# Counting softmax denominators with wide products, hoisting the gate's x half, and pairing the value products of an attention stage

## The edit

Three things are changed. The denominators are made by four products of 512 columns with a 128x32 stationary matrix of ones, one to each group of 32 partitions; ScalarE copies them to y, a new side item "den" turns them by four transposes, and VectorE copies one column in 32 to denoms. The gate's part from x is made in the prologue, four one-column products for each chunk of x, and kept in SBUF. The values' products of two key tiles are issued one after the other at even tiles, and none at odd ones. With that the side items "xr", "turn" and "rest", the division, the gate, the mix, the normalisation and the store come two to four key tiles later. The declarations of three semaphores are left out below.

```diff
@@ -713,6 +713,7 @@
...
         logits = sb("logits", [P, QT])
+        gate_x_logits = sb("gate_x_logits", [P, NT])
         beta = sb("beta", [P, QT])
@@ -758,7 +762,8 @@
...
         SECOND_QUERIES = (6, 8, 12, 14)
-        COUNT_AT, XR_AT, DIVIDE_AT, GATE_AT, TURN_AT, MIX_AT, REST_AT, NORM_AT, STORE_AT = 4, 5, 6, 7, 7, 10, 11, 16, 18
+        COUNT_AT, XR_AT, DIVIDE_AT, GATE_AT, TURN_AT, MIX_AT, REST_AT, NORM_AT, STORE_AT = 4, 9, 8, 9, 9, 12, 13, 18, 20
+        DEN_AT = 7
         QUERY_AT = (19, 21, 23, 25)
@@ -771,7 +776,7 @@
...
 
-        den_cols, part_cols, gate_x_cols = slice(0, 16), slice(16, 32), slice(32, 36)
+        part_cols = slice(0, 16)
 
@@ -786,6 +791,7 @@
...
                     put(t, (kind, c - 1))
+                order[DEN_AT].append(("den", c - 1))
             if c + 2 < NC:
@@ -817,11 +823,11 @@
...
 
-        ON_SIDES = ("query", "first", "score", "xr", "turn", "rest")
+        ON_SIDES = ("query", "first", "score", "den", "xr", "turn", "rest")
         sequence = [item for item in first_order() if item[0] in ON_SIDES]
...
             sequence += [item for items in side_order(c) for item in items if item[0] in ON_SIDES]
-        sequence += [(kind, NC - 1) for kind in ("xr", "turn", "rest")]
+        sequence += [(kind, NC - 1) for kind in ("den", "xr", "turn", "rest")]
         number_of = {item: number for number, item in enumerate(sequence)}
@@ -989,6 +995,13 @@
...
 
+                def copy_counts(c):
+
+                    act.wait_ge(counted, c + 1)
+                    at_least(act, y_out, 16 * c)
+                    act.activation(y[:, :, :].rearrange("p t d -> p (t d)"), bank(ROW_BANK), ACT.Copy)\
+                        .then_inc(counts_read, 1)
+
                 def gate(c):
@@ -1027,11 +1040,14 @@
...
                                         maximum(item)
+                                if c > 0 and t == COUNT_AT + 1:
+                                    copy_counts(c - 1)
                                 if c > 0 and t == GATE_AT:
...
                 copy_sums(NC - 1)
+                copy_counts(NC - 1)
                 gate(NC - 1)
@@ -1057,6 +1073,11 @@
...
                     mm.then_inc(values_done, 1)
+                    for t in range(QT):
+                        at = QT * kc + t
+                        mm = nc.tensor.matmul(bank(ROW_BANK)[:, at:at + 1], XT(kc)[:, t * P:(t + 1) * P],
+                                              gate_x[:, 0:1], start=True, stop=True)
+                    mm.then_inc(gate_x_done, 1)
 
@@ -1064,6 +1085,7 @@
...
                     at_least(pe, gate_parts_read, c - 1)
+                    pe.wait_ge(gate_x_read, 1)
                     for h in range(HEADS):
@@ -1092,6 +1114,10 @@
...
                                               K[0:96, h, kc * CHUNK:(kc + 1) * CHUNK], start=True, stop=True)
+                    if kind == "den":
+                        pe.wait_ge(counts_read, item[1] + 1)
+                        for t in range(QT):
+                            mm = nc.tensor.transpose(dst[:, t * D:(t + 1) * D], y[:, t, :], ident[:, :])
                     if kind == "xr":
@@ -1148,25 +1174,19 @@
...
                     total = E_sum if c < NC - 1 else E_pair[:, 0, :]
-                    for t in range(QT):
-                        for h in range(HEADS):
-                            at = den_cols.start + HEADS * t + h
-                            mm = nc.tensor.matmul(bank(ROW_BANK)[:, at:at + 1],
-                                                  total[:, h * CHUNK + t * P:h * CHUNK + (t + 1) * P],
-                                                  ones[:, 0:1], start=True, stop=True)
+                    for h in range(HEADS):
+                        mm = nc.tensor.matmul(bank(ROW_BANK)[h * C:(h + 1) * C, :], ones[:, :],
+                                              total[:, h * CHUNK:(h + 1) * CHUNK], start=True, stop=True)
                     mm.then_inc(counted, 1)
...
                     pe.wait_ge(sums_read, c + 1)
+                    pe.wait_ge(counts_read, c + 1)
                     for t in range(QT):
                         at = part_cols.start + HEADS * t
-                        nc.tensor.matmul(bank(ROW_BANK)[:, at:at + HEADS], att_sums[:, t * P:(t + 1) * P],
-                                         gate_att[:, :], start=True, stop=True)
-                    for t in range(QT):
-                        at = gate_x_cols.start + t
-                        mm = nc.tensor.matmul(bank(ROW_BANK)[:, at:at + 1], XT(c)[:, t * P:(t + 1) * P],
-                                              gate_x[:, 0:1], start=True, stop=True)
+                        mm = nc.tensor.matmul(bank(ROW_BANK)[:, at:at + HEADS], att_sums[:, t * P:(t + 1) * P],
+                                              gate_att[:, :], start=True, stop=True)
                     mm.then_inc(gate_parts_done, 1)
@@ -1186,19 +1206,21 @@
...
                         score(c, t, 3)
-                        if t > 0:
-                            sum_values(c, t - 1)
-                        elif c > 0:
-                            sum_values(c - 1, NT - 1)
+                        if t % 2 == 0 and (c > 0 or t > 0):
+                            for before in (2, 1):
+                                sum_values(c if t > 0 else c - 1, (t - before) % NT)
                         sides(items[3:5])
...
                             count(c - 1)
+                        if c > 0 and t == DEN_AT:
                             gate_parts(c - 1)
                         sides(items[5:])
-                sum_values(NC - 1, NT - 1)
+                for t in (NT - 2, NT - 1):
+                    sum_values(NC - 1, t)
+                count(NC - 1)
+                side(("den", NC - 1))
+                gate_parts(NC - 1)
                 side(("xr", NC - 1))
-                count(NC - 1)
-                gate_parts(NC - 1)
                 side(("turn", NC - 1))
@@ -1219,6 +1241,9 @@
...
                         .then_inc(values_ready, 1)
+                    if kc == KC - 1:
+                        dve.wait_ge(gate_x_done, KC)
+                        nc.vector.tensor_copy(gate_x_logits[:, :], bank(ROW_BANK)[:, 0:NT]).then_inc(gate_x_read, 1)
 
@@ -1280,6 +1305,9 @@
...
                             row_maxima(0, t, number, first_maxima[:, t, :, :])
+                    if kind == "den":
+                        nc.vector.tensor_copy(denoms[:, :], src.rearrange("p (g c) -> p g c", c=C)[:, :, 0])\
+                            .then_inc(side_read, 1)
                     if kind == "xr":
@@ -1319,16 +1347,15 @@
...
                     den = bank(ROW_BANK)
-                    dve.wait_ge(counted, c + 1)
+                    dve.wait_ge(side_read, number_of["den", c] + 1)
                     dve.wait_ge(gate_parts_done, c + 1)
-                    chain.link(nc.vector.tensor_copy(denoms[:, :], den[:, den_cols]))
                     chain.link(nc.vector.scalar_tensor_tensor(denoms[:, :], denoms[:, :], 0.0, denoms[:, :],
...
                         logits[:, :], logit_parts[:, :].rearrange("p (t h) -> p t h", h=HEADS), AX.X, ALU.add))
-                    nc.vector.tensor_tensor(logits[:, :], logits[:, :], den[:, gate_x_cols], ALU.add)\
+                    nc.vector.tensor_tensor(logits[:, :], logits[:, :], gate_x_logits[:, QT * c:QT * (c + 1)], ALU.add)\
                         .then_inc(gate_parts_read, 1)
@@ -1408,9 +1435,9 @@
...
                 add_last(NT - 1)
-                sides([("xr", NC - 1)])
+                sides([("den", NC - 1)])
                 divide(NC - 1)
-                sides([("turn", NC - 1)])
+                sides([("xr", NC - 1), ("turn", NC - 1)])
                 mix(NC - 1)
```

More of the change, by code:

```diff
@@ L744, in graph_kernel @@
         gate_parts_read = sem("gate_parts_read")
+        gate_x_done = sem("gate_x_done")
+        gate_x_read = sem("gate_x_read")
+        counts_read = sem("counts_read")
         part2_chain = sem("part2_chain")
```

## The program it belongs to

```python
def _transformer_conv(x, adj, Wq, bq, Wk, bk, Wv, bv, Ws, bs, Wb):   # H = 4 heads, C = 32
    q = (x @ Wq + bq).reshape(n, H, C)
    k = (x @ Wk + bk).reshape(n, H, C)
    v = (x @ Wv + bv).reshape(n, H, C)
    attn = jnp.einsum('nhc,mhc->hnm', q, k) / np.float32(np.sqrt(C))
    mask = adj == 0.0
    neg = jnp.where(mask[None], -jnp.inf, attn)
    m = jnp.max(neg, axis=-1, keepdims=True)
    all_inf = jnp.isneginf(m)
    e = jnp.where(mask[None], 0.0, jnp.exp(neg - jnp.where(all_inf, 0.0, m)))
    denom = jnp.sum(e, axis=-1, keepdims=True)
    alpha = e / jnp.where(denom == 0.0, 1.0, denom)
    out = jnp.einsum('hnm,mhc->hnc', alpha, v)
    out = jnp.transpose(out, (1, 2, 0)).reshape(n, C * H)
    x_r = x @ Ws + bs
    beta = jax.nn.sigmoid(jnp.concatenate([out, x_r, out - x_r], axis=-1) @ Wb)
    return beta * x_r + (1.0 - beta) * out
```

## Baseline

| what | before |
|---|---|
| median of three runs | 3002.82 us |
| the profiled execution's own time | 3006.88 us |
| its span | 3005.1 us |
| busy over the span: PE / DVE / ACT / POOL | 95% / 83% / 57% / 53% |
| 1700 to 1880 us (most of the prologue): PE / DVE busy of 180 us, granted clock | 144.49 / 159.22 us, 0.77 |
| 1880 to 2780 us (six chunks): waits of PE for ACT's exponentials, for DVE's maxima | 12.5 us, 11.9 us |
| the same stretch: waits of POOL for an accumulating DMA, for mask_q | 104.3 us, 86.8 us |
| E_sum<-E_pair, issue to landing, median | 7.3 us |
| its share of the chain of waits that ended last | 13% |

### Profiler output for the unedited kernel

One profiled execution on the slowest core, in us unless ns is written; L12 is line 12 of the kernel. 1 busy time (PEld: TensorE's weight loads), 2 busy tenths in 40 slices (PEclk: granted clock), 3 DMA queues, 4 the chain that ended last, 5 costly groups with the idle time before them and its releaser, 6 DMA issues. The chain is left out here.

```text
span 3005.1 us, 38374 instructions
## 1 busy us (share of the span) xinstructions
PE 2846.2 (95%) x12864; PEld 1857.3 (62%) x12864; DVE 2487.9 (83%) x3691; ACT 1719.4 (57%) x1869; POOL 1602.7 (53%) x999
## 2 busy tenths in 40 slices
PE   8999999999999999989998788999999999999998
PEld 6778777877887776767886444444444444444433
DVE  6898887888888886878898897978687868787967
ACT  5676676666666665656665314545454545555554
POOL 3455554556564452435554304767676767676720
PEclk9999999999999999999999778999999999999998
DMA  9999999899997886868998446989898989898951
GB/s 378 348 353 330 340 353 325 329 344 351 339 356 270 313 326 230 291 213 325 358 364 293 147 130 185 240 220 237 217 237 214 233 203 242 217 230 218 229 120 43
DMA packets 173868, 803.23 MB, mean 267 GB/s; under 512 B 18288, under 2 KB 24176, under 8 KB 108144
## 3 DMA queue, kind: packets, MB, share of 16 engines
q1 hardware_dynamic: 139296, 681.63, 64.0%
q0 software_dynamic: 32256, 117.45, 19.6%
q10 hardware_dynamic: 2128, 1.78, 0.2%
HBM read 674.96 MB, written 2.10 MB: 225 GB/s over the span
## 5 line engine op out<-in xcount | busy, mean ns | idle before, releaser
L576 DVE TENSOR_TENSOR adj_lo<-raw,adj_hi 128x2048 fp32r<-128x2048 f32 x512 | 1201.8, 2368 | 232.8 <-ACT adj_hi L377 227.2
L377 ACT ACTIVATE adj_hi<-raw 128x2048 fp32r<-128x2048 f32 x512 | 978.8, 1916 | 478.2 <-DMA raw<-adj_t_dram 315.3
L1022 ACT ACTIVATE E<-psum 128x512 f32<-128x512 f32 x1024 | 577.2, 596 | 539.1 <-PE psum L1126 463.6
L927 POOL TENSOR_TENSOR E_pair<-E 128x1024 f32<-128x1024 f32 x224 | 576.6, 2585 | 221.7 <-ACT E L1022 130.7
L1261 DVE CUSTOM_DVE_ANT_0 masked<-psum,mask_q 128x512 bf16<-128x512 f32 x896 | 569.5, 684 | 83.0 <-PE psum L1093 80.4
L457 PE MATMUL psum<-adj_hi,x_hi 128*128 128x512 f32 x2048 | 589.0, 410 | 33.3 <-POOL x_lo L340 15.8
L1126 PE MATMUL psum<-Q,K 98*128 98x512 f32 x1024 | 577.2, 597 | 0.0
L464 PE MATMUL psum<-adj_lo,x_hi 128*128 128x512 f32 x2048 | 556.8, 394 | 17.2 <-DVE adj_lo L576 17.2
L460 PE MATMUL psum<-adj_hi,x_lo 128*128 128x512 f32 x2048 | 557.7, 395 | 1.9 <-issue 1.9
L457 PEld LDWEIGHTS psum<-adj_hi,x_hi 128*128 128x128 f32 x2048 | 387.8, 192 | 143.3 <-issue 44.0
L464 PEld LDWEIGHTS psum<-adj_lo,x_hi 128*128 128x128 f32 x2048 | 386.7, 190 | 107.8 <-DVE adj_lo L576 26.7
(11 more groups left out here) (153 smaller groups left out, 2128.2 us busy)
## 6 DMA issues: line engine op xcount, KB each, us to landing
raw<-adj_t_dram SPq DMA_DIRECT2D x448, 1024.0 KB, 6.9
E_sum<-E_pair POOLq DMA_DIRECT2D x224, 512.0 KB, 7.2
raw<-adj_dram SPq DMA_DIRECT2D x64, 1024.0 KB, 7.1
raw_q<-adj_dram SPq DMA_DIRECT2D x128, 512.0 KB, 6.1
raw_t<-adj_t_dram SPq DMA_DIRECT2D x128, 512.0 KB, 4.7
K<-E SPq DMA_DIRECT2D x96, 64.0 KB, 2.0
out_dram<-y SPq DMA_DIRECT2D x8, 256.0 KB, 3.0
w_sb<-weights_dram ACTq DMA_DIRECT2D x1, 960.0 KB, 8.8
```

The costliest lines, as they stand in the source:

```text
L377: act.activation(adj_hi[:, slot, :], raw[:, slot, :], ACT.Copy, **sums)\
L576: nc.vector.tensor_tensor(adj_lo[:, slot, :], raw[:, slot, :], adj_hi[:, slot, :].bitcast(F32), ALU.subtract)\
L927: pool.tensor_tensor(E_pair[:, q % 2, part_], E[:, q % 2, part_], E[:, 2 + q % 2, part_], ALU.add)\
L1022: act.activation(E[:, exp_slot(t), h * CHUNK:(h + 1) * CHUNK], bank(h % 2), ACT.Exp)\
```

## Timing with the edit

Run time went down by 1.6%.

The changed kernel takes 2959.91 us (median of 4, 2953.25 to 2963.95); the kernel before, timed beside it, 3005.89 us. The ratio is 0.9842, with a 95% interval of 0.9819 to 0.9866. The forecast was 2961 us.

The account below looks back on a forecast made before the run. TensorE was taken to set the attention stage's pace, with DMA and VectorE close behind. Pairing 38 us, counting 23 us and gate 9 us sum to 70 us; 60%, 42 us, gives 2961 us, between 2928 and 2990 us.

Parts of the forecast that it names:

- TensorE sets the pace in the attention stage: Attention stage: TensorE busy 173.92 of 180 us, with DMA engines at 0.93 and VectorE at 145 of 180 us close behind.
- Counting saves 2.9 us a chunk, the gate's x half a net 9 us, 32 us in all: Chunks: wide counting saves 23 us in all; the gate's x half leaves with 14.2 us, less 5 us in the prologue.
- The prologue pays 5 us for the gate's x half: Prologue, where VectorE is the busier engine: the gate's x half comes back there, charged at 5 us.
- Each pair of joined bursts saves 0.34 us, 38 us in seven chunks: Value products on TensorE: 0.14 us from joining plus an estimated 0.2 us from entering and leaving, 16 pairs a chunk.
- Sixty per cent of TensorE's saving comes through: Whole kernel: of the 70 us summed on TensorE alone, 42 us were taken as the gain.
- The accumulating DMAs of E_sum hold the rest: Attention chunks: these DMAs hold GpSimd and through it the exponentials; at 0.93 DMA share, 150 us shrinks to 140 at most.
- VectorE gets its score tiles less evenly: Attention stage: score tiles reach VectorE less evenly, a reason not to expect the full 70 us; no size of its own.
- The last chunk gains nothing from the pairing: Last chunk: it has no side items and alternates with ScalarE, so pairing was counted for seven chunks only.
- The other side: Attention stage: 1.9 us bursts starve VectorE, adding 0.6 us to each of 112 pairs, for 3010 us; slower by over 0.5%: 0.03.

## Afterwards

### Why the prediction was right in its time and wrong in its reasons

The main cause of the measured outcome is the wide counting together with the gate's x half in the prologue: these alone took the kernel from 3008.0 to 2967.6 us, 40.5 us, while the whole change took 46 us beside its own runs of before (3005.9 to 2959.9 us). The pairing of the value products alone made the kernel 7.8 us slower. The forecast of 2961 us, against 2959.9 us measured, came out of two errors of opposite sign, so that its closeness is luck: by the forecast's 60 per cent the counting half was to give 19 us and the pairing 23 us. Wide counting and the early gate half weren't run apart; of TensorE's summed time in the six chunks, the narrow counting had 29.5 us and the gate's x half 10.7 us.

- **TensorE sets the pace in the attention stage.** Right. In the six middle chunks it was busy 874 of 902 us, and the counting half, which took 36.7 us from that busy time, shortened those chunks by 31.7 us.
- **Counting saves 2.9 us a chunk, the gate's x half a net 9 us, 32 us in all.** Right in mechanism, too small (and 4.2 - 1.0 - 0.5 is 2.7, not 2.9). The narrow products were priced by their summed time alone, 4.2 us a chunk, and the products around them as unchanged. In the kernel before, one counting with the gate's parts held TensorE 8.28 us at a mean granted clock of 0.62, and the next 3.9 us of ordinary work ran at 0.50, the 1.2 GHz level, so that a score product took 0.99 us instead of 0.59 us. Of the 36.7 us less busy time, 29.6 us are the products removed less those added (29.5 + 10.7 - 7.0 - 3.6 us); the other 7.1 us are, on balance, products that stayed and became shorter, the gate's attention part from 8.8 to 5.7 us and the x_r products from 11.5 to 7.5 us among them. The last chunk, where the division waits for the counting, gained too: from the seventh counting to the end 117.4 us became 110.5 us with the counting half alone.
- **The prologue pays 5 us for the gate's x half.** Too much. The 64 products took 9.1 us there, TensorE's busy time rose from 93.5 of 132 us to 99.1 of 133 us, and the stretch from the first key product to the first masked score was 136.4 us before, 136.4 us with the counting half alone and 134.6 us after: VectorE, busy for 124 of 132 us, paces it, and the products fit into TensorE's gaps.
- **Each pair of joined bursts saves 0.34 us, 38 us in seven chunks.** The size is right where nothing waits, and the step from there to the kernel's time is what failed. With nine score tiles of the next chunk and no wait, two key tiles took 8.21 us unpaired (2247.76 to 2255.97 us with the counting half alone) and 7.91 us paired (2252.50 to 2260.41 us), so 0.30 us less. But over the six chunks the pairing beside the wide counting cut TensorE's busy time by 20.2 us and raised its idle time by 16.2 us, and beside the narrow one it cut 7.8 us and raised 14.8 us. That second saving is smaller because the granted clock fell more often: by an estimate that adds up the granted clock of the profile in slices, 48 us were lost to it where 32 us were lost before, and at an equal clock both savings are 20 to 24 us. It fell beside waits that the pairing had made longer. At one odd key tile in each chunk VectorE works 3.8 us on the sum and the norm of the chunk before, TensorE no longer has value products to do meanwhile, and it waits 1.97 us with the whole change where it waited 1.39 us with the counting half alone. The waits that grew were those for VectorE's maxima (13.5 to 28.4 us with the pairing alone) and, from the counting half alone to the whole change, those for the exponentials (14.6 to 20.2 us) and for the maxima (11.9 to 19.7 us), while ScalarE's own waits for GpSimd's additions grew from 45.3 to 85.4 us (with the pairing alone they did not grow: 38.6 to 34.7 us).
- **Sixty per cent of TensorE's saving comes through.** This is the step that was wrong as a rule: one discount was put on both terms. The counting half came through nearly whole (31.7 of 36.7 us in the six chunks), the pairing hardly at all: beside the wide counting the medians put it at 8 us faster, inside the uncertainty of the two ratios (0.9842 and 0.9853), and alone at 8 us slower. The reading that fits these numbers, argued and not tested by itself, is this. A saving that removes a block in which the other engines stand still (VectorE busy 0.89 of 8.20 us, ScalarE 0.00) shortens their path as well. A saving that only packs TensorE's own work denser leaves them the same work in less time.
- **The accumulating DMAs of E_sum hold the rest.** Borne out for the counting half only. With these DMAs cut to an eighth, the kernel before fell by 23.5 us and the one with wide counting and without the pairing by 44.3 us, to 2923.3 us, so that counting and gate were worth 61.3 us instead of 40.5 us. In the six chunks this gain is 51.1 us instead of 31.7 us, and by the same estimate 12 of these 19 us are clock: with small DMAs and wide counting the granted clock stayed at 1.00, where 12 us were lost to it with full DMAs. For the pairing it is not borne out: with the DMAs cut it cost 10.1 us (2933.4 us paired), and 20 us were lost to the clock that the unpaired kernel did not lose.
- **VectorE gets its score tiles less evenly.** Seen in the longer waits for its maxima, but its reductions aren't what decides: with them halved, the pairing was worth 6.2 us (2951.9 to 2945.7 us). The wait that returned in every chunk stood behind VectorE's sum and norm, which this cut leaves as they are.
- **The last chunk gains nothing from the pairing.** Right: from the seventh counting to the end it took 110.5 us without the pairing and 111.6 us with it, and beside the narrow counting 117.4 and 120.5 us. It lost a little, in one profile each.
- **The other side: joined bursts starve VectorE and TensorE then waits 0.6 us more a pair.** The mechanism is there, but the forecast's size for it was too large: TensorE's idle time rose by 14.8 and 16.2 us over 96 pairs, 0.15 to 0.17 us a pair, and the counting half's saving stood against it.

What stays open is who takes the rest of the pairing's 0.30 us in the middle chunks. The one wait that was followed explains about 0.6 of some 2.7 us of added idle time a chunk (16.2 us in six). GpSimd takes a part: with its additions and DMAs cut, the pairing gave those chunks 14.5 us where it had given 4.0 us, in one profile each. But by the medians of whole runs it was still worth only 10.1 us there, as against some 29 us that 96 undisturbed pairs would give, and the rest lies in waits for VectorE and ScalarE that no single relief removed. A kernel with VectorE and GpSimd both relieved wasn't tried, nor one that pairs the values at other tiles.

### What to carry to other kernels

Price a block of narrow products by the stretch that it holds TensorE, with the granted clock of that stretch and of the one behind it, and not by the sum of its rows: 8.3 us of busy time at 0.62 also slowed the next 4 us. When TensorE is at 97% and VectorE at 80%, ask of each saving whether the other engines were working at that moment; one that removes a stretch in which they stood still is kept, one that packs TensorE's work among theirs can be largely handed back as waits. Look at the granted clock beside each new wait as well: the same pairing spared TensorE 20 to 25 us at an equal clock in five comparisons, and in two of them a lower clock took back 16 and 20 us. And test the parts of a compound change apart, even when the sum was forecast within 2 us.

### What the runs showed of the hardware

The granted clock fell while the profile had TensorE busy without a gap: products of one and of four columns with a 128x128 weight load each, 48 instructions in 8.2 us, took it to a mean of 0.62 and then to 0.50. Where the clock stayed up for longer into the block, in one counting of the kernel with the pairing alone, the same 32 instructions took 3.63 us instead of 5.01 us:

```profile
2288.59 3.63 PE L1154 MATMUL psum<-ones,E_sum 128*128 128x1 f32 x32
```

The second surprise is on VectorE. The addition of four numbers per partition to the logits now takes its second operand from SBUF instead of PSUM, and grew more than tenfold on average; in the groups of DVE of the six chunks, before and then after (busy, mean ns | idle before):

```profile
L1331 DVE TENSOR_TENSOR logits<-logits,psum 128x4 f32<-128x4 f32 x6 | 0.9, 158 | 0.2
```

```profile
L1358 DVE TENSOR_TENSOR logits<-logits,gate_x_logits 128x4 f32<-128x4 f32 x6 | 11.0, 1838 | 0.2
```

In the last chunk, where GpSimd adds nothing, the same instruction took 0.16 us, and with GpSimd's additions cut to 128 of 1024 columns it took 0.16 us in all eight chunks. The Trainium skill, "SBUF — State Buffer", section "SBUF: two separate sides", says that a VectorE operation with two SBUF inputs and a GpSimd operation that reads SBUF lock each other out for a whole instruction. By that rule, the trace agrees: GpSimd's additions take about 2.6 us each, and the slowest of these small additions took 2.92 us. Reading the operand from SBUF spared TensorE its products but cost VectorE some 10 us in six chunks.
